# Two fused FFN layers: the int8 product of a batch in one block, base products in alternating bank pairs, and a new opening

**Profile.** The page is one execution under the profiler, slowest core; times in us unless marked ns, Lnnn a source line. Parts: engine busy times, 40 slices in busy tenths (PEclk is TensorE's granted clock), DMA queues, the critical chain, the costliest instruction groups (busy, mean ns, idle before and its releaser), DMA issues.

```text
span 408.0 us, 5577 instructions
## 1 busy us (share of the span) xinstructions
PE 348.9 (86%) x2189; PEld 277.9 (68%) x2189; DVE 143.2 (35%) x322; ACT 90.8 (22%) x173; POOL 100.9 (25%) x100
## 2 busy tenths in 40 slices
PE   5399988778999759996799759977999779979994
PEld 4175456567788647875588648865788658868884
DVE  5325164653153303522054205340253205422244
ACT  0421172422223111312032202301131203220211
POOL 4500012364013400360024200440036002430225
PEclk9586999899999998999699989998899889999998
DMA  7999315320200160006100340016000520030022
GB/s 234 279 409 408 119 42 175 122 80 27 38 0 2 27 218 2 0 2 178 66 2 1 92 154 0 2 18 228 0 2 0 148 98 0 2 122 2 0 104 103
DMA packets 10143, 35.73 MB, mean 88 GB/s; under 512 B 1941, under 2 KB 3221, under 8 KB 8327
## 3 DMA queue, kind: packets, MB, share of 16 engines
q1 hardware_dynamic: 9330, 34.09, 25.2%
q10 hardware_dynamic: 532, 0.77, 0.7%
q0 software_dynamic: 256, 0.52, 0.5%
HBM read 23.84 MB, written 8.39 MB: 79 GB/s over the span
## 4 chain that ended last, share of the span: by engine, by line
PE 74%; DMA 15%; SPq 5%; DVE 3%; ACT 1%; issue 1%; POOLq 0%; POOL 0%; DVEq 0%
PE pY L905 14%; PE pY L906 13%; PE pY L907 13%; PE acc L949 12%; DMA xr<-in_x_dram 6%; DMA out_dram<-xr 5%; SPq L211 4%; PE pY L806 4%; DMA a_raw<-in_A_dram 3%; PE pG L881 2%; PE pG L882 2%; PE pY L921 1%; PE acc L776 1%; PE pG L776 1%; PE pT L933 1%; PE pY L823 1%
## 5 line engine op out<-in xcount | busy, mean ns | idle before, releaser
L905 PE MATMUL pY<-wb_hi,x1h 128*128 128x512 f32 x256 | 110.7, 432 | 20.8 <-DVE quant L703 17.3
L906 PE MATMUL pY<-wb_lo,x1h 128*128 128x512 f32 x256 | 105.0, 410 | 0.0
L907 PE MATMUL pY<-wb_hi,x1h 128*128 128x512 f32 x256 | 104.7, 409 | 0.0
L345 POOL TENSOR_TENSOR xr<-scaled,xr 128x512 f32<-128x512 f32 x28 | 35.6, 1283 | 194.2 <-DVE scaled L714 194.2
L905 PEld LDWEIGHTS pY<-wb_hi,x1h 128*128 128x128 f32 x256 | 51.2, 200 | 36.3 <-DVE quant L703 20.7
L907 PEld LDWEIGHTS pY<-wb_hi,x1h 128*128 128x128 f32 x256 | 51.0, 199 | 12.1
L338 POOL TENSOR_TENSOR x1h<-xr,x1h 128x512 fp32r<-128x512 f32 x32 | 41.3, 1301 | 69.8 <-ACT x1h L466 69.8
L906 PEld LDWEIGHTS pY<-wb_lo,x1h 128*128 128x128 f32 x256 | 51.1, 200 | 8.8
L949 PE MATMUL acc<-a_t,w_t 128*128 128x256 bf16 x448 | 51.4, 273 | 0.0
L949 PEld LDWEIGHTS acc<-a_t,w_t 128*128 128x128 bf16 x448 | 42.7, 98 | 8.4 <-issue 3.7
L493 ACT ACTIVATE a_bf<-quant 128x512 bf16<-128x512 f32 x32 | 19.7, 630 | 122.1 <-DVE quant L703 122.1
(11 more groups left out here) (148 smaller groups left out, 312.3 us busy)
## 6 DMA issues: line engine op xcount, KB each, us to landing
out_dram<-xr SPq DMA_DIRECT2D x7, 1024.0 KB, 4.2
xr<-in_x_dram SPq DMA_DIRECT2D x6, 1024.0 KB, 4.8
w_t<-in_W_dram SPq DMA_DIRECT2D x8, 512.0 KB, 16.0
wst<-in_Wb_dram SPq DMA_DIRECT2D x8, 512.0 KB, 15.9
xst<-in_x_dram SPq DMA_DIRECT2D x6, 512.0 KB, 9.4
xr<-in_x_dram SPq DMA_DIRECT2D x4, 512.0 KB, 11.5
lora_r<-b SPq DMA_DIRECT2D x24, 64.0 KB, 2.3
r<-ub SPq DMA_DIRECT2D x21, 64.0 KB, 2.4
```

The lines of the kernel that those rows point to most:

```text
L345: nc.gpsimd.tensor_tensor(view, scaled[:, mp % 2, :].rearrange("p (m j n) -> p m j n", m=2, j=2), view, ALU.add).then_inc(out_ready, 1)
L905: nc.tensor.matmul(pY[half][:, :], hi, wb_hi[:, k, cols], start=(k == 0), stop=False)
L906: nc.tensor.matmul(pY[half][:, :], hi, wb_lo[:, k, cols], start=False, stop=False)
L907: nc.tensor.matmul(pY[half][:, :], lo, wb_hi[:, k, cols], start=False, stop=False)
```

**Old kernel.**

- time, median of 3 runs: 412.64 us (408.20 to 413.58)
- the profiled execution: 409.69 us, its span 408.0 us
- mean granted TensorE clock of it: 0.935
- TensorE busy: 348.9 us (86%)
- VectorE / ScalarE / GpSimd busy: 143.2 / 90.8 / 100.9 us
- chain that ended last, by engine: PE 74%, DMA 15%, SPq 5%, DVE 3%
- chain, largest lines: L905, L906, L907 (product) 14, 13, 13%; L949 (int8) 12%; xr<-in_x_dram 6%; out_dram<-xr 5%

**Task.**

```python
# layer 0: rank-16 adapters chosen per batch, then base product + expert-mixed low rank
c0 = einsum(einsum(x, B[ids0]), A[ids0])                 # rank 16
H  = c0 @ W0.T + b0;  z = c0 @ A_ffn
gates = softmax over 8 experts of (H[odd, :8]/max|.| + z LiMEs/max|.|)/2, top-2 soft mask, normalised
x1 = x + H + 2 * (z * (gates @ LiMEs)) @ Bmat
# layer 1: base product + rank-16 adapters, then an int8 product
y  = x1 @ Wb.T + bb + (x1 @ A1[ids1].T) @ B1[ids1].T
a_s = max|y| per token / 127;  a = round(y / a_s)        # int8 range
out = x1 + (a @ W8.T) * a_s * weight_scale
```

**Patch.** Odd tiles now make their base product in the banks acc, even tiles in pY (`y_bank`). All four int8 blocks of a batch stand between the next batch's two tiles; the preparation of the batch after moves later in the loop. Stores and loads of x are made in halves of a batch and come ahead of the low-rank rows in the sync engine's program. The opening loads whole rows of A1 and transposes them on TensorE, loads Wb whole into the place of its low half instead of through five staging tiles, and warms TensorE up with 70 transposes instead of 28. The diff, cut to its core:

```diff
-WST = 5
-WARM_UP = 28
+WARM_UP = 70
...
-        a1_raw = at("a1_raw", 32, [P, NB, KC, RK])
+        wb_raw = at("wb_raw", 32, [P, KC, D])
+        a1_rows = at("a1_rows", 176, [P, D])
...
+        def y_bank(t, half):
+            return acc[half] if t % 2 else pY[half]
...
             sp.dma_start(ids_s[0:1, :], ids.rearrange("(o n) -> o n", o=1)).then_inc(ids_in, 16)
-            sp.dma_start(a0_raw[:, :, :, :], A0).then_inc(a0_in, 16)
             sp.dma_start(b0_raw[:, :, :, :], B0).then_inc(b0_in, 16)
...
-            for b in range(NB):
+            for b in range(KH):
                 adapter = sp.value_load(ids_s[0:1, NB + b:NB + b + 1], min_val=0, max_val=NA1 - 1)
-                sp.dma_start(a1_raw[:, b, :, :], A1[bass.ds(adapter, 1)].rearrange("a p k r -> p (a k) r")
+                sp.dma_start(a1_rows[b * RK:(b + 1) * RK, :], A1[bass.ds(adapter, 1)].rearrange("a r d -> (a r) d")
                              ).then_inc(a1_in[b], 16)
+            sp.dma_start(a0_raw[:, :, :, :], A0).then_inc(a0_in, 16)
+            sp.dma_start(early_s[:, :], early).then_inc(early_in, 16)
...
+            for i in range(2 * KH):
                 half, pair = divmod(i, KH)
-                wait_from(sp, wb_split, i - WST + 1)
-                sp.dma_start(wst[i % WST][:, :, :], Wb[half, :, 2 * pair:2 * pair + 2, :]).then_inc(wb_in[i % WST], 16)
+                rows = slice(2 * pair, 2 * pair + 2)
+                sp.dma_start(wb_raw[:, rows, half * HALF:(half + 1) * HALF], Wb[half, :, rows, :]).then_inc(wb_in[i], 16)
...
             for b in range(NB):
+                for part_of in range(2):
+                    if b >= 1:
+                        store(b - 1, part_of)
+                        if b + 2 < NB:
+                            load_x(b + 2, part_of)
+                if b + 2 < NB:
+                    load_r1(b + 2)
                 if b < LAST:
                     load_lora(b + 1)
-                if b + 2 < NB:
-                    load_r1(b + 2)
-                if b >= 1:
-                    store(b - 1)
-                    if b + 2 < NB:
-                        sp.wait_ge(stored[(b - 1) % 3], 16 * ((b - 1) // 3 + 1))
-                        load_x(b + 2)
...
-                if b < LAST:
-                    make_c(b + 1)
-                    low_of_c(b + 1)
                 quantise(t)
                 if b >= 1:
-                    scale_out(b - 1, 0)
-                    scale_out(b - 1, 1)
+                    for mp in range(4):
+                        scale_out(b - 1, mp)
                 if b < LAST:
+                    make_c(b + 1)
+                    low_of_c(b + 1)
                     low_of_h(b + 1)
                     for c in range(4):
                         make_x1(b + 1, c)
-                if b >= 1:
-                    scale_out(b - 1, 2)
-                    scale_out(b - 1, 3)
                 quantise(t + 1)
...
+            for b in range(NB):
+                pe.wait_ge(a1_in[b], 16)
+            for k in range(KC):
+                last = nc.tensor.transpose(pG[k // KH][:, (k % KH) * P:(k % KH + 1) * P], a1_rows[:, k * P:(k + 1) * P], ident[:, :])
+                if k % KH == KH - 1:
+                    last.then_inc(a1_turned, 1)
...
             def bank_free(t, half):
                 if t == 0:
                     pe.wait_ge(u_split, half + 1)
+                elif t == 1:
+                    pe.wait_ge(ut_copied, half + 1)
+                elif t % 2 == 0:
+                    pe.wait_ge(quant_ready, 2 * (t - 2) + half + 1)
                 else:
-                    pe.wait_ge(quant_ready, 2 * (t - 1) + half + 1)
+                    pe.wait_ge(scaled_ready, 4 * (t // 2 - 1) + 3 + half)
...
             for b in range(NB):
                 t = 2 * b
                 bank_free(t, 0)
                 product(t, 0, range(0, 2))
                 if b >= 1:
                     transpose_a(t - 1)
...
                 lora_b(t, 0)
+                bank_free(t, 1)
+                product(t, 1, range(KC))
+                lora_b(t, 1)
                 if b < LAST:
                     project_even(b + 1)
-                bank_free(t, 1)
-                product(t, 1, range(0, 4))
+                if b >= 1:
+                    for mp in range(4):
+                        by_w8(b - 1, mp)
+                bank_free(t + 1, 0)
+                product(t + 1, 0, range(0, 2))
+                transpose_a(t)
+                product(t + 1, 0, range(2, 4))
                 if b < LAST:
                     low_rank(b + 1)
                     mixing(b + 1)
-                product(t, 1, range(4, KC))
-                lora_b(t, 1)
-                if b >= 1:
-                    by_w8(b - 1, 0)
-                    by_w8(b - 1, 1)
-                bank_free(t + 1, 0)
-                product(t + 1, 0, range(0, 2))
-                transpose_a(t)
+                product(t + 1, 0, range(4, KC))
+                lora_b(t + 1, 0)
+                bank_free(t + 1, 1)
+                product(t + 1, 1, range(0, 2))
                 if b < LAST:
                     lora_a(b + 1)
-                product(t + 1, 0, range(2, 4))
+                product(t + 1, 1, range(2, 4))
                 if b < LAST:
                     update(b + 1, 0)
                     update(b + 1, 1)
-                product(t + 1, 0, range(4, 6))
+                product(t + 1, 1, range(4, 6))
                 if b < LAST:
                     update(b + 1, 2)
                     update(b + 1, 3)
-                product(t + 1, 0, range(6, KC))
-                lora_b(t + 1, 0)
-                if b >= 1:
-                    by_w8(b - 1, 2)
-                    by_w8(b - 1, 3)
-                bank_free(t + 1, 1)
-                product(t + 1, 1, range(KC))
+                product(t + 1, 1, range(6, KC))
                 lora_b(t + 1, 1)
```

More of the change, by code:

```diff
@@ L122, in ffn_kernel @@
         qu_s = at("qu_s", 76, [P, P])
+        hs = at("hs", 76.5, [P, NB, NE])
+        logit = at("logit", 76.75, [P, NB, NE])
+        prob = at("prob", 77, [P, NB, NE])
+        gate = at("gate", 77.25, [P, NB, NE])
+        top8 = at("top8", 77.5, [P, NB, NE])
+        expand = at("expand", 77.75, [NM, NL])
+        amax = at("amax", 78, [P, 2])
+        gmax = at("gmax", 78.03125, [P, 2])
+        ginv = at("ginv", 78.0625, [P, 2])
+        stat = at("stat", 78.09375, [P, NB])
+        part = at("part", 78.125, [P, 4], I32)
+        iota8 = at("iota8", 78.15625, [P, NE], I32)
+        iota8_f = at("iota8_f", 78.1875, [P, NE])
+        ids_s = at("ids_s", 78.25, [1, 2 * NB], I32)
+        first_act = at("first_act", 78.3125, [P, 1])
+        e32 = at("e32", 78.5, [P, 2 * RK])
+        p_t = at("p_t", 96, [NM, NB, CG, 2 * RK])
+        early_s = at("early_s", 100, [P, KC * NM + 2 * NE])
+        m1 = early_s[:, 0:KC * NM].rearrange("p (k c) -> p k c", k=KC)
+        lm_t, b0_bc = early_s[0:RZ, KC * NM:KC * NM + NE], early_s[:, KC * NM + NE:KC * NM + 2 * NE]
+        pl = at("pl", 101.5, [P, NB, 2 * NE])
+        rt = at("rt", 102, [P, KC, 2 * RZ])
+        w8_raw = at("w8_raw", 96, [P, KC, D // 4], I32)
         w0_t = at("w0_t", 104, [P, 2, KC, HALF])
-        w8_raw = at("w8_raw", 96, [P, KC, D // 4], I32)
-        wst = [at(f"wst{s}", kb, [P, 2, HALF]) for s, kb in enumerate((176, 180, 184, 96, 100))]
+        bb_in, bb_lo, bb_hi = at("bb_in", 136, [1, D]), at("bb_lo", 136, [1, D], F32R), at("bb_hi", 140, [1, D], F32R)
+        a1_rows = at("a1_rows", 176, [P, D])
+        b1_raw = at("b1_raw", 180, [P, D])
+        r_raw = at("r_raw", 184, [P, D])
         bias_g, ones_g = marks[:, 0:1], marks[:, 1:2]
@@ L145, in ffn_kernel @@
         w0_in = [sem(f"w0_in{i}") for i in range(2 * KH)]
-        wb_in = [sem(f"wb_in{s}") for s in range(WST)]
+        wb_in = [sem(f"wb_in{i}") for i in range(2 * KH)]
         xm_in = [sem(f"xm_in{s}") for s in range(3)]
@@ L149, in ffn_kernel @@
         r1_first = [sem(f"r1_first{half}") for half in range(2)]
-        stored = [sem(f"stored{s}") for s in range(3)]
+        stored = [[sem(f"stored{s}{part_of}") for part_of in range(2)] for s in range(3)]
         masks, marks_set, chain = sem("masks"), sem("marks_set"), sem("chain")
@@ L156, in ffn_kernel @@
         b_picked, a1_picked, a0_picked, sel_made = sem("b_picked"), sem("a1_picked"), sem("a0_picked"), sem("sel_made")
+        a1_turned = sem("a1_turned")
         bx_done, bx_read = sem("bx_done"), sem("bx_read")
@@ L192, in x_arrived @@
             else:
-                engine.wait_ge(xm_in[b % 3], 16 * ((b - 2) // 3 + 1))
+                engine.wait_ge(xm_in[b % 3], 32 * ((b - 2) // 3 + 1))
+        def y_bank(t, half):
+            return acc[half] if t % 2 else pY[half]
         def split_order(t, half):
@@ L242, in first_rows_of_u @@
                 move(r1[96 + RK:P, cols], ub[0:RK, 1, cols]).then_inc(r1_first[half], 16)
-            for i in range(WST):
-                load_wb(i)
             sp.wait_ge(lora_zero, 1)
```

(128 more changed lines are left out.)

36 lines of the change are left out of this document (removed).

**Outcome.** Faster: a run takes 5.9% less time than it did.

The kernel takes 386.05 us (median of 4 runs, 385.16 to 389.12) against 411.14 us before (4 runs): a ratio of 0.9407, 95% interval 0.9333 to 0.9482. The forecast was 388.5 us, 380 to 397.

A forecast was written before the change was run, and what follows sets the result against it. From about 60 us on TensorE was taken to bound the kernel, busy 86% of the span. Gains of 17.8 (x waits) + 1 (banks) + 4.5 (opening) + 1 (clock), about 24 us, gave 388.5 us, range 380 to 397.

The forecast's parts named there:

- x waits, 17.8 us, go: Even-half projection, five waits for the x transfer: earlier store and load and a later projection remove the whole 17.8 us.
- The other ending of the forecast: Not over 2% faster, about 405 us: x1 chain adds some 2.5 us wait per batch, opening gains nothing; within 2% 0.04.
- The wait for quantisation mostly moves from the product's banks to the turn: Eight bank waits, 17.3 us: six matmuls hide 1.4 us each, about 2.1 us stays at the turn; about 1 us gained.
- The four passes that the forecast named: Between product's end and turn: mag, two quant passes of 0.75 us and the 0.63 us integer cast, some 3.5 of 3.9 us.
- Clock, about 1 us, one dip: In the loop: one clock dip after an x wait, nearly 2 us, should vanish; counted as 1 us in the sum.
- The opening gains 4.5 us: Before the loop: whole-row A1 loads and longer warm-up give 2 us of start and 2 to 3 us of clock.
- The 2.8 us wait for split weights stays: In the opening: the 2.8 us wait for the split weights is set by ScalarE's order and stays.

**Why the prediction was right, and where it was not.**

The main cause of the gain: TensorE no longer waits for x. Before, five waits for the x transfer took 17.8 us and each was followed by a spell of matmuls at the lower of the two clocks; after, no such wait is left. With the sync engine's order (store and load ahead of the low-rank rows) and the later place of the projection both put back, 21.9 us of x waits returned and the kernel took 422.8 us, ratio 1.021 to the kernel before: without these two moves the rest of the change gains nothing by itself.

Point by point, with what the forecast had said:

- *x waits, 17.8 us, go.* Right, 17.8 us. But the two moves are not both needed: with the sync order alone put back, x landed about 15 us after the end of a batch's products, at the latest just when it was asked for, and the ratio was 0.9404, as the change's 0.9407; with the projection's place alone put back no x wait came, at a ratio of 0.9496. The other ending of the forecast, a new wait of 2.5 us a batch for x1, did not come: no wait for x1 is among those of the changed kernel.
- *The wait for quantisation mostly moves from the product's banks to the turn (the transposes of the previous tile's quantised values), about 1 us gained.* Right in mechanism: 17.3 us at the banks became 15.7 + 1.1 us at the turn, because the turn needs the last quantised half and the rest of the product stands behind the turn in TensorE's program. The four passes that the forecast named add up to 2.8 us and not to some 3.5; with three small scale operations between them it is 3.4 us from the end of the product to the end of the cast (361.11 to 364.49 us, kernel before). With the turn two slices later the kernel took 374.5 us. Mis-sized in what the pairs are worth: with all products in one pair of banks, the rest as changed, it took 394.6 us, some 5 us more than the kernel with the old sync order in the same session. Of these, 2.1 us are idle time in the profile; the granted clock of four of its five runs was lower, and why is not shown.
- *Clock, about 1 us, one dip.* Mis-sized. In the kernel before all five x waits, and two of the eight bank waits, were followed by such a spell, together 50 product matmuls of 0.57 us or more after 85 us; after the change 22. They follow each other at 0.43 in place of 0.23 us, so 28 x 0.2 = 5.6 us.
- *The opening gains 4.5 us.* Wrong, and this is the step that failed: it loses 4.9 us (first base product at 64.99 us, not 60.14). The longer warm-up ended before the data was there; TensorE idled 1.7 and then 3.6 us, and the projections began at the lower clock as before, at 18.04 us instead of 17.32. A1's rows came earlier, as forecast (TensorE turned them from 13.4 us), but the chain names A0, now loaded after A1: it took 8.0 us to land, at 15.4, and VectorE picked it ahead of A1's columns. No run puts A0 back, so this cause is read from the trace alone. The first half of the u product got faster, 8.70 against 9.65 us, and by its second half the two openings are level (45.36 against 45.44 us). The 4.9 us arise behind that, 3.0 of waiting and 1.6 of u matmuls at the lower clock, from a new dependency: u's copy overlies the bias rows in SBUF and has to wait until they are moved, and the moves stand behind all eight Wb transfers (4 MB) in the sync engine's queue and behind GpSimd, which now makes the low half of the bias row after its all-reduce (at 44.0 us). In the kernel before the bias rows had a place of their own, and nothing waited for a move that took 14.2 us. With the low half made ahead of the all-reduce again the move still landed at 51.1 us; with the moves ahead of Wb as well the first base product started at 60.45 us.
- *The 2.8 us wait for split weights stays.* Right, it is 3.3.

About 24 us less were forecast, and that the total came so close is in part luck: in the profiled executions the opening fell 9.4 us short of the forecast, the clock gave 4.6 us more than forecast, and 1.6 us came from elsewhere. From the first base product to the end it is 408.0 - 60.1 = 347.9 us before and 387.4 - 65.0 = 322.4 after, 25.5 us less: 17.8 of x waits, 0.5 of the moved wait, 5.6 of clock, and 1.6 us that stay unexplained. Less 4.9 of opening, that is the 20.6 us by which the spans differ; the medians differ by 25.1, as the profiled execution is the slowest of the changed kernel's runs (389.1 us, granted clock 0.956, the others 0.963 to 0.967).

The Trainium skill's page TensorE: Matmul & The Clock Gate, section "HAM oscillation — how this bites in real kernels", tells of a kernel whose wait for each tile's DMA throttles the clock again, so that the cost is paid at every tile. The trace agrees: five x waits, five spells at 0.43 us a matmul. The Trainium skill's page Perfetto Trace Analysis, section "Matmuls", has independent groups rotate through PSUM banks so that evacuation overlaps the next group's matmuls. Here the first six matmuls did overlap (1.4 us), and an instruction behind them that needs the evacuated data took up the rest.

**What to carry to other kernels.**

When a wait is taken off one instruction, look at the next instruction in that engine's program that needs the same data: with alternating banks 16.8 of 17.3 us stood there, and moving that instruction two slices later brought some 12 us more. Price an idle time of TensorE with the slow matmuls that follow it, from the timeline. When a tile is laid over another, the copy into it inherits the last reader of the old one; here that was a 4 KB move in a queue behind 4 MB, and it held the copy until 50.8 us.

**What the runs showed of the hardware.**

- Waits of only 2 us can be followed by the lower clock: in the changed kernel three of the seven turn waits of 2.0 us behind the loop's first batches were (7 or 8 product matmuls in a row 0.43 us apart); with waits of 1.0 us, in the kernel with the turn two slices later, the granted clock was 1.00 over the same 240 us.
- The move of one 4 KB row took 3.7 us to land when it was issued 6.7 us after the issue of the large loads ahead of it in its queue had ended (at 47.1 us, changed kernel), and 8.9 us when 1.4 us after it (at 42.2 us, GpSimd's order put back). In the kernel before, at 32.4 us, 1.2 us after it, it took 14.2 us.
